# Causal masks as 32-token diagonal blocks on column quarters, in a two-attention transformer block on eight cores

### What is the reference?

```python
# attention A, 256 tokens
scores = einsum('bqhd,bkhd->bhqk', q, k) * scale + slopes * rel
scores = where(pos_k <= pos_q, scores, -1e30)
out = einsum('bhqk,bkhd->bqhd', softmax(scores), v) @ Wout.T
...
# feed-forward: base product plus top-2 of 8 low-rank experts
result = x @ W_base.T + b_base
delta  = einsum('bner,eor->bno', h * route_w, B)
...
# attention B on the same (4, 256, 512): q, k, v with biases, scores / sqrt(16), causal, softmax, then Wo and bo
x = x + A(layernorm(x)); x = x + F(layernorm(x))
x = x + B(layernorm(x)); x = x + F(layernorm(x))
```

### What was edited?

Each mask becomes a step of its own in the schedule, behind the score matmuls of its bank. It no longer covers the whole 128 tokens: only the 32x32 blocks on the diagonal are masked by matmuls, each of 32 identity columns on one 32-column quarter of the array. The other blocks that a query must not see are hidden through contracted rows: HIDE_ROWS goes from 2 to 6, in attention A too, where the rows fit among those already contracted. "s" and "st" may hold three banks each where they held two. The scheduler's lengths are 0.27 us for a bank's scores and 0.1 or 0.07 us for its mask, mask steps count as quarter work, one PACE value goes from 1.0 to 0.9, and the SHIFT table is new, so that the order of all steps is computed anew.

```diff
-ALIBI_ROWS, PEAK_ROWS, HIDE_ROWS = 6, 3, 2
+BLOCK = 32
+ALIBI_ROWS, PEAK_ROWS, HIDE_ROWS = 6, 3, 2 * (P // BLOCK - 1)
...
-                add("s", (l, t, n), "PE", (0.54, 0.41)[t] if l == A else (0.43, 0.37)[t], landed, take="s")
-                add("s_max", (l, t, n), "DVE", 0.61, [("s", l, t, n)], give="s")
+                add("s", (l, t, n), "PE", 0.27, landed, take="s")
+                add("s_mask", (l, t, n), "PE", 0.1 if t == EARLY else 0.07, [("s", l, t, n)])
+                add("s_max", (l, t, n), "DVE", 0.61, [("s_mask", l, t, n)], give="s")
...
-                add("st", (l, t, n), "PE", (0.53, 0.4)[t] if l == A else (0.66, 0.45)[t], [("peak_rows", l, t, g)], take="st")
+                add("st", (l, t, n), "PE", 0.27, [("peak_rows", l, t, g)], take="st")
+                add("st_mask", (l, t, n), "PE", 0.1 if t == EARLY else 0.07, [("st", l, t, n)])
...
-PACE = ((15.0, 0.83), (30.0, 1.0), (1000.0, 0.83))
+PACE = ((15.0, 0.83), (30.0, 0.9), (1000.0, 0.83))
...
-MOST = {"s": 2, "st": 2, "products": 2, "turns": 2, "pv": 2}
+MOST = {"s": 3, "st": 3, "products": 2, "turns": 2, "pv": 2}
...
-    return 1 if step[0] == "pv" else 2 if step[:2] == ("s", B) else 0
+    return 1 if step[0] in ("pv", "s_mask", "st_mask") else 2 if step[:2] == ("s", B) else 0
...
-                if l == A:
-                    ins = pe.matmul(dst[:, :, keys - P:], eye, mask_s[t].rearrange("p (j k) -> p j k", j=1).broadcast_to([P, columns, P]),
-                                    start=False, stop=True, skip_group_check=True)
-                else:
-                    mask = mask_s[t][:, own(t)].rearrange("p (j k) -> p j k", j=1).broadcast_to([P, columns, OWN])
-                    at_ = keys - P + own(t).start
-                    for side in range(0, P, OWN):
-                        ins = pe.matmul(dst[side:side + OWN, :, at_:at_ + OWN], eye[:, own(t)], mask,
-                                        start=False, stop=True, skip_group_check=True, tile_position=(0, side))
-                ins.then_inc(S["s"], 1)
+            def s_mask(l, t, n):
+
+                columns, keys = columns_per_bank(l, t), (t + 1) * P
+                dst = bank("s", l, t, n).rearrange("p (j k) -> p j k", j=columns)
+                for side in range(0, P, queries(l)):
+                    for b in range(0, queries(l), BLOCK):
+                        at_ = b if l == A else own(t).start + b
+                        keys_of = slice(keys - P + at_, keys - P + at_ + BLOCK)
+                        ins = pe.matmul(dst[side + b:side + b + BLOCK, :, keys_of], eye[:, at_:at_ + BLOCK],
+                                        mask_s[t][:, at_:at_ + BLOCK].rearrange("p (j k) -> p j k", j=1).broadcast_to([P, columns, BLOCK]),
+                                        start=False, stop=True, skip_group_check=True, tile_position=(0, side + b))
+                ins.then_inc(S["s_mask"], 1)
...
-                tokens = slice(0, P) if l == A else own(t)
-                pe.matmul(dst[:, 0:per * nq].rearrange("p (e q) -> p e q", e=per), eye,
-                          mask_st[t][:, tokens].rearrange("p (e q) -> p e q", e=1).broadcast_to([P, per, nq]),
-                          start=False, stop=True, skip_group_check=True).then_inc(S["st"], 1)
+
+            def st_mask(l, t, n):
+
+                per, nq = heads_per_bank(l, t), queries(l)
+                dst = bank("st", l, t, n)[:, 0:per * nq].rearrange("p (e q) -> p e q", e=per)
+                first = 0 if l == A else own(t).start
+                for b in range(0, nq, BLOCK):
+                    at_ = first + b
+                    ins = pe.matmul(dst[at_:at_ + BLOCK, :, b:b + BLOCK], eye[:, at_:at_ + BLOCK],
+                                    mask_st[t][:, at_:at_ + BLOCK].rearrange("p (e q) -> p e q", e=1).broadcast_to([P, per, BLOCK]),
+                                    start=False, stop=True, skip_group_check=True, tile_position=(0, at_))
+                ins.then_inc(S["st_mask"], 1)
...
-                act.wait_ge(*done("st", l, t, n))
+                act.wait_ge(*done("st_mask", l, t, n))
...
-                dve.wait_ge(*done("s", l, t, n))
+                dve.wait_ge(*done("s_mask", l, t, n))
...
+    hide_k, hide_q = np.zeros((2, HIDE_ROWS, 2, P), np.float32)
+    for t, p in enumerate(positions):
+        place = np.argsort(np.argsort(p[::BLOCK])).repeat(BLOCK)
+        for b in range(1, P // BLOCK):
+            r = t * (P // BLOCK - 1) + b - 1
+            hide_k[r, t] = np.where(place == b, 1.0, 0.0)
+            hide_q[r, t] = np.where(place < b, -(2.0 ** 100), 0.0)
```

More of the change, by code:

```diff
@@ L177, in work @@
                 landed = [("spread", l, i, K, 2) for i in range(t + 1)] + [("spread", *queries_of(l, t), Q, 2), ("in", "rows", 0) if l == A else ("load", LOAD_OF["rows"])]
-                add("s", (l, t, n), "PE", (0.54, 0.41)[t] if l == A else (0.43, 0.37)[t], landed, take="s")
-                add("s_max", (l, t, n), "DVE", 0.61, [("s", l, t, n)], give="s")
+                add("s", (l, t, n), "PE", 0.27, landed, take="s")
+                add("s_mask", (l, t, n), "PE", 0.1 if t == EARLY else 0.07, [("s", l, t, n)])
+                add("s_max", (l, t, n), "DVE", 0.61, [("s_mask", l, t, n)], give="s")
                 g = n * per // GH
-                add("st", (l, t, n), "PE", (0.53, 0.4)[t] if l == A else (0.66, 0.45)[t], [("peak_rows", l, t, g)], take="st")
-                add("exp", (l, t, n), "ACT", 0.49, [("st", l, t, n)] + [("pv", *quad_of(*e)) for e in before(exps, (l, t, n), PT_RING)], give="st")
+                add("st", (l, t, n), "PE", 0.27, [("peak_rows", l, t, g)], take="st")
+                add("st_mask", (l, t, n), "PE", 0.1 if t == EARLY else 0.07, [("st", l, t, n)])
+                add("exp", (l, t, n), "ACT", 0.49, [("st_mask", l, t, n)] + [("pv", *quad_of(*e)) for e in before(exps, (l, t, n), PT_RING)], give="st")
             for g in range(GROUPS):
@@ L273, in result_of @@
     return step[:UNIT[step[0]]] if step[0] in UNIT else step
-RINGS = ("st", "exp", "pv", "o_copy", "o_turn", "o_norm", "peak_pieces", "peak_turn", "peak_copy", "peak_rows", "load", "in", "w_high", "late_high", "w_low", "bias_pieces")
+RINGS = ("st", "st_mask", "exp", "pv", "o_copy", "o_turn", "o_norm", "peak_pieces", "peak_turn", "peak_copy", "peak_rows", "load", "in", "w_high", "late_high", "w_low", "bias_pieces")
 OF_K_OR_Q = ("qk_bias", "qk", "qk_out", "qk_power", "qk_norm", "turn", "lift", "piece_high", "piece_rest", "piece_mid", "piece_low", "spread")
[L280 to L287, removed]
[3 rows of a table removed]
[L291 to L315, removed]
[4 rows of a table removed]
-         54.2, ('xt', 1, 0): 86.2, ('xt', 1, 1): -97.0, ('xt_copy', 0, 0): 27.6, ('xt_copy', 0, 1): -78.9, ('xt_copy', 1, 0): -38.8, ('xt_copy',
-         1, 1): -4.2, ('xt_high', 1, 0): 1.4, ('xt_high', 1, 1): -3.2, ('xt_low', 1, 1): 6.3}
@@ new lines @@
+SHIFT = {('at', 0, 0): -7.1, ('at', 0, 1): 3.7, ('at', 1, 1): -14.1, ('at_copy', 0, 0): 60.6, ('at_copy', 0, 1): 347.9, ('at_copy', 1, 1): -8.2,
+         ('at_low', 0, 0): -145.6, ('at_low', 0, 1): -5.9, ('bias_pieces',): 11.5, ('exp', 0, 0): 212.0, ('exp', 0, 1): 185.9, ('exp', 1, 0):
+         -5.6, ('exp', 1, 1): 98.1, ('ffn', 0, 0): -2.6, ('ffn', 0, 1): -162.7, ('ffn', 1, 1): -47.8, ('ffn_low', 0, 0): 61.9, ('ffn_low', 0, 1):
+         21.5, ('ffn_low', 1, 1): 161.4, ('ffn_out', 0, 0): -16.5, ('ffn_out', 0, 1): 5.9, ('ffn_out', 1, 1): -102.6, ('ffn_rest', 0, 0): 12.8,
+         ('ffn_rest', 0, 1): -39.1, ('ffn_rest', 1, 1): -91.5, ('h', 0, 0): 6.7, ('h', 0, 1): 28.0, ('h', 1, 1): 89.7, ('hwt', 0, 0): -1.7,
+         ('hwt', 0, 1): -5.8, ('hwt', 1, 1): -7.7, ('hwt_copy', 0, 0): -154.9, ('hwt_copy', 0, 1): 43.3, ('hwt_copy', 1, 1): 124.8, ('in',):
+         -19.9, ('late_high', 'base', 0): -93.1, ('late_high', 'base', 1): 97.5, ('late_high', 'base', 2): 2.6, ('late_high', 'base', 3): -31.1,
+         ('late_high', 'v_b', 0): -37.2, ('late_high', 'v_b', 1): 87.3, ('late_high', 'v_b', 2): -34.0, ('late_high', 'v_b', 3): -92.5, ('lift',
+         0, 0, 0): -52.6, ('lift', 0, 0, 1): -19.5, ('lift', 0, 1, 0): -32.7, ('lift', 0, 1, 1): -36.9, ('ln1_norm', 0, 0): -12.9, ('ln1_norm',
[3 rows of a table added]
+         0, 1): 16.1, ('ln2_stats', 1, 1): 173.8, ('load',): 13.7, ('o_copy', 0, 1): 2.4, ('o_copy', 1, 0): 97.3, ('o_copy', 1, 1): 41.7,
+         ('o_norm', 0, 0): 31.9, ('o_norm', 0, 1): -12.6, ('o_norm', 1, 1): 148.6, ('o_turn', 0, 1): -59.3, ('o_turn', 1, 1): 42.7, ('peak_copy',
+         0, 0): 139.5, ('peak_copy', 0, 1): 51.1, ('peak_copy', 1, 0): 43.9, ('peak_copy', 1, 1): 8.8, ('peak_pieces', 0, 0): 186.9,
+         ('peak_pieces', 0, 1): 22.6, ('peak_pieces', 1, 0): 17.8, ('peak_pieces', 1, 1): 28.2, ('peak_rows', 0, 0): 21.2, ('peak_rows', 0, 1):
+         143.9, ('peak_rows', 1, 0): -0.9, ('peak_rows', 1, 1): -167.4, ('peak_turn', 0, 0): -0.1, ('peak_turn', 0, 1): 25.4, ('peak_turn', 1,
```

(43 more changed lines are left out.)

### Where does the old version spend its time?

How to read it: one execution, slowest core, us unless ns; L and a number is a source line. 1 busy time by engine, 2 the same in 40 slices (tenths; PEclk the granted TensorE clock), 3 DMA queues, 4 the chain that set the end, 5 groups by cost and what they waited for, 6 DMA issues and landing times.

```text
span 139.9 us, 3161 instructions; the slowest of 8 cores (138.7 to 139.9 us)
## 1 busy us (share of the span) xinstructions
PE 124.4 (89%) x1177; PEld 81.9 (59%) x1178; DVE 84.0 (60%) x182; ACT 55.8 (40%) x133; POOL 45.9 (33%) x104
## 2 busy tenths in 40 slices
PE   6799999793979989879999989989999997999780
PEld 2254445341546658558887666979966665753650
DVE  4612776879975997576765786752385930135332
ACT  3030037994014644636872044053201347930310
POOL 2200111287252894876410160630026440000500
PEclk9999999999599999999999999999999999999997
DMA  4899983789575561554475524344771000000001
GB/s 119 208 324 280 230 363 114 200 205 245 153 168 106 154 154 35 165 184 139 137 116 167 176 52 172 99 112 124 201 207 39 10 2 9 5 0 0 5 0 75
DMA packets 12334, 18.38 MB, mean 131 GB/s; under 512 B 2031, under 2 KB 7799, under 8 KB 11895
## 3 DMA queue, kind: packets, MB, share of 16 engines
q1 hardware_dynamic: 11886, 18.09, 46.5%
q10 hardware_dynamic: 432, 0.07, 0.3%
HBM read 12.32 MB, written 0.26 MB: 90 GB/s over the span
## 4 chain that ended last, share of the span: by engine, by line
PE 49%; DMA 18%; SPq 11%; DVE 9%; ACT 4%; issue 3%; POOL 2%; ACTq 1%; POOLq 0%
SPq L641 11%; PE ps_pool L753 8%; PE ps_pool L718 8%; PE ps_pool L700 6%; PE ps_pool L709 6%; DMA w_base<-wbase 5%; PE ps_pool L847 5%; PE ps_pool L902 4%; DMA w_low<-wlow 4%; PE ps_pool L823 3%; DMA x<-tokens 3%; PE ps_pool L889 2%; DMA w_qkv<-wqkv 2%; PE ps_pool L915 2%; DMA tri<-const 2%
## 5 line engine op out<-in xcount | busy, mean ns | idle before, releaser
L1174 DVE TENSOR_REDUCE pm<-ps_pool 128x2 f32<-128x512 f32 (+1 forms) x36 | 23.0, 682 | 3.8 <-PE ps_pool L795 1.9
L1009 ACT ACTIVATE pt<-ps_pool 128x512 f32<-128x512 f32 x36 | 20.4, 614 | 9.6 <-PE ps_pool L826 6.5
L709 PE MATMUL ps_pool<-w_qkv,xt 128*128 128x512 f32 x48 | 21.5, 594 | 0.0
L709 PEld LDWEIGHTS ps_pool<-w_qkv,xt 128*128 128x128 f32 x48 | 8.6, 190 | 9.2 <-issue 8.6
L790 PE MATMUL ps_pool<-kt_a,qt_a 112*128 112x128 bf16 (+1 forms) x64 | 9.8, 267 | 3.0 <-issue 2.3
L753 PEld LDWEIGHTS ps_pool<-xt,w_qkv 128*128 128x128 f32 x96 | 11.0, 192 | 1.7 <-issue 1.7
L753 PE MATMUL ps_pool<-xt,w_qkv 128*128 128x128 f32 x96 | 11.4, 276 | 0.7 <-ACT xt L936 0.7
L826 PE MATMUL ps_pool<-masks 128*128 128x256 bf16 (+1 forms) x36 | 11.2, 310 | 0.0
L996 ACT ACTIVATE nmt<-ps_pool 24x128 bf16<-24x128 f32 (+1 forms) x16 | 4.2, 260 | 17.3 <-PE ps_pool L809 17.3
L847 PE MATMUL ps_pool<-pt,v 128*17 128x128 f32 (+1 forms) x384 | 10.4, 247 | 0.0
L944 ACT ACTIVATE qf<-ps_pool,bias_t 128x128 f32<-128x128 f32 x16 | 6.0, 450 | 10.5 <-PE ps_pool L700 10.5
(11 more groups left out here) (121 smaller groups left out, 243.7 us busy)
## 6 DMA issues: line engine op xcount, KB each, us to landing
w_qkv<-wqkv SPq DMA_DIRECT2D x12, 256.0 KB, 3.4
w_qkv<-wqkv SPq DMA_DIRECT2D x2, 1024.0 KB, 11.4
kt_a<-pieces_t SPq DMA_DIRECT2D x12, 128.0 KB, 2.4
qt_a<-pieces_t SPq DMA_DIRECT2D x12, 128.0 KB, 2.5
kt_b<-pieces_t SPq DMA_DIRECT2D x12, 128.0 KB, 2.4
w_qkv<-wk_first SPq DMA_DIRECT2D x4, 256.0 KB, 6.8
...
w_base<-wbase SPq DMA_DIRECT2D x4, 256.0 KB, 3.8
```

The source lines that it names most:

```text
L709: ins = pe.matmul(bank(*unit), a[:, c, :], w[:, c, :], start=c == 0, stop=c == KC - 1)
L1009: nc.scalar.activation(pt[:, k % PT_RING, :], bank("st", l, t, n), ACT.Exp, scale=HD ** -0.5).then_inc(S["exp"], 1)
L1174: nc.vector.tensor_reduce(pm[:, unit_no[(l, t)], columns * n:columns * (n + 1)], bank("s", l, t, n).rearrange("p (j k) -> p j k", j=column ...
```

### What were the times without the change?

| | |
|---|---|
| median time of 3 runs | 142.97 us |
| time of the profiled execution | 141.74 us |
| its span on the slowest core | 139.9 us |
| TensorE matmul busy | 124.4 us (89%), 1177 instructions |
| VectorE busy | 84.0 us (60%) |
| ScalarE busy | 55.8 us (40%) |
| GpSimd busy | 45.9 us (33%) |
| chain that ended last, PE's share | 49% |
| chain, share of DMA and of the SyncE queue | 18% and 11% |
| mask matmuls: L826 (st), L795 (s of A), L801 (s of B) | 36, 24, 24 |

### What did the forecast say?

The prediction took TensorE to bound the kernel from the scores to the tail. About 4.1 us saved by masks less 3.2 us for mode changes gave 0.9 us net, so 142.1 us against 142.97, range 139.2 to 145.2 us.

### Faster or slower?

Change in run time: +0.98%.

The changed kernel took 144.7 us (median of 7 runs, 143.64 to 144.91) where the kernel before took 143.09 us: a ratio of 1.0098 with a 95% interval of 1.0055 to 1.0141, slower by about 1%. The forecast was 142.1 us, a small gain.

The account below looks back on a forecast made before the run.

Parts of the forecast that it names:

- That TensorE bounds the kernel where the change acts: From scores to tail, TensorE's slices stand at eight to ten tenths; the change is worth PE time removed less added.
- What the masks save: Quarter masks save 1.9 us on 16 wide and 1.4 us on 32 narrow masks in attention A; together about 4.1 us.
- Attention B's share of the saving: In attention B, 4 wide score-transposed masks save 0.4 us, 8 narrow ones 0.4 us, the score masks next to nothing.
- What the changes of array mode cost: Around runs of masks, a change costs about 0.09 us, a round trip 0.18; 18 extra round trips cost 3.2 us.
- The prediction's way to a slower kernel: Mask runs stay single: 50 round trips cost 9 us against 4.1 saved, about 147 us; chance 0.16 of over 2% slower.

### Why was the prediction wrong?

**The main cause.** With the short quarter masks in attention A (four matmuls of 64 or 128 columns, each on a 32-column quarter of TensorE) the engine's granted clock falls from 2.4 to 1.2 GHz (0.50) for up to 13.7 us, on some cores and not on others, and the time is that of the slowest of 8 cores. In the profile of the changed kernel the two cores that stood at 0.50 for 13.7 us took 53.6 and 54.0 us from attention A's first score to attention B's first product; the two that never fell there took 49.0 and 51.2 us. In later runs, on one chip, the form of the masks was changed and the new order kept. Over the cores that stayed clear of the 0.81 level, the short masks had a mean clock of 0.968 and a mean span of 138.9 us. Wide masks, each one matmul over all 128 tokens as in the kernel before, had 0.996 and 136.8 us; wide ones in attention A alone had 0.996 and 137.1 us. Masks that stay on quarters but stream as many columns as the wide ones had 0.997. The kernel before had 138.5 us there. With short quarter masks in the order of the kernel before, the clock stood at 0.50 for up to 30.7 us, and no core had a span under 146 us where the cores of the kernel before that were clear of 0.81 had 138.6 us.

The Trainium skill's page "TensorE: Matmul & The Clock Gate", in "What's actually happening", says that the array's clock is set by how busy it has recently been, and that its idle level is 1.2 GHz. The traces agree in the level, 0.50, and in the direction: fewer streamed columns, lower clock. They add that an engine shown busy all the time can be at the lower level, as core 1 is from 41.5 to 55 us.

**The step that failed** is that the sum held no term for the clock: it took the durations of rows at full clock and let them stand for the changed kernel, with a gain of 0.9 us. In its place the runs show stretches at 0.50 and at 0.81. For the slowest core of the changed kernel's profile, an estimate of what they cost, stage by stage: 4.6 us in attention A at 0.50 (2.4 us, if it is held against the other core that did not fall); 2.7 us ahead of A's first score, where the clock stood at 0.81 from 14 us on, against the 32.6 us of a core with wide masks in the same order (two cores of the changed kernel that had the full clock there, in a later run, took 32.7 and 32.3 us); and 0.7 us in B's products, again at 0.81. That is 5.8 to 8.0 us of a span of 143.1 us. The 135.1 us that are left when 8.0 are taken off are put together from several cores, and no core of the changed kernel measured them. Against the slowest core of the kernel before (139.9 us) it is 3.2 us longer: 0.7 us ahead of the scores, 1.4 us in attention A, 0.7 us in B's products and 0.4 us behind them.

**That TensorE bounds the kernel where the change acts** was right at 0.81 and only half right at full clock. These are attention A and its feed-forward, from first score to B's first product, on one core each that kept the full clock there: the changed kernel, wide masks in its order, quarter masks as long as the wide ones in its order, and, from another chip, the kernel before (from:to, length, then busy us of PE, TensorE's matmuls, of PEld, its weight loads, and of VectorE, ScalarE and GpSimd, then granted clock, DMA share, GB/s):

```profile
33.90:84.70 50.80, 46.80 (x661) 32.84 (x659) 37.67 (x93) 22.67 (x58) 24.00 (x51) 1.00 0.55 133
32.60:82.70 50.10, 47.77 (x516) 34.82 (x516) 38.42 (x94) 23.45 (x59) 23.94 (x51) 1.00 0.56 144
32.90:84.60 51.70, 50.73 (x660) 34.38 (x660) 38.49 (x94) 23.33 (x59) 23.98 (x51) 1.00 0.52 144
34.40:85.70 51.30, 47.62 (x516) 34.56 (x516) 37.59 (x94) 23.38 (x58) 24.35 (x51) 1.00 0.50 133
```

The short masks take 3.9 us of busy time off TensorE against the long ones, and the stage becomes only 0.9 us shorter; TensorE is not busy for 4.0 us of it, of which 2.8 us are waits for VectorE (1.2 us for a maximum, 1.0 us for `at_l`) and for a transfer of k (0.6 us).

**What the masks save** was about right in TensorE's time: in attention A 3.3 us were forecast, of 4.1 us in all, and 3.9 us less of busy time were measured. In the kernel's time it arrives where the clock is lower: among cores held at 0.81 the quarter masks as long as wide ones took 153.1 us and the short ones 148.3 us, 4.8 us, or 4.8 x 0.81 = 3.9 us if it were all TensorE's at full clock. Over the cores clear of 0.81, where the falls come on top, the same two had 138.4 and 138.9 us. Attention B's share of the saving, put at 0.8 us, did not show in either direction: with wide masks in A alone the mean span was 137.1 us, with wide masks in both 136.8 us.

**What the changes of array mode cost** was right for one and wrong in number and in total. In the changed kernel four score matmuls of 128 columns, followed by a quarter mask, hold PE for 0.33 us where they held it for 0.22 us, and the mask with its way back takes 0.17 us:

```profile
38.63 0.40 PE L797 MATMUL ps_pool<-kt_a,qt_a 112*128 112x128 bf16 x4
38.96 0.24 PE L809 MATMUL ps_pool<-masks 128*32 128x128 bf16 x4
39.13 0.40 PE L797 MATMUL ps_pool<-kt_a,qt_a 112*128 112x128 bf16 x4
```

The kernel before, with a wide mask behind four score matmuls of 128 columns:

```profile
42.83 0.39 PE L823 MATMUL ps_pool<-qt_a,kt_a 112*128 112x128 bf16 x4
43.05 0.38 PE L826 MATMUL ps_pool<-masks 128*128 128x512 bf16 x1
43.27 0.38 PE L790 MATMUL ps_pool<-kt_a,qt_a 112*128 112x256 bf16 x2
```

So the change into quarters costs about 0.11 us where 0.09 was forecast (this core was at 2.4 GHz there), and a bank with its mask alone takes 0.50 us against 0.44 us for the wide pair in the kernel before: a quarter mask alone loses even where it replaces 512 columns. The prediction had 18 extra round trips, 36 changes. By the order of steps that the kernel's scheduler computes, the new order has 105 changes where the same order with wide masks has 52, so 53 are extra (the kernel before has 36 in all). The forecast cost was 3.2 us. Measured with equal columns, the 53 cost 1.6 us of span on cores at full clock and 3.4 us on cores at 0.81. At 0.11 us each they would be 5.8 us, so most of that does not show in the span at full clock: more changes than forecast cost less there than forecast. The Trainium skill's "TensorEngine Tiling (Array Packing)", in "Key Properties", says that a change of tiling mode drains the engine; the 0.11 us agrees.

The prediction's way to a slower kernel, 9 us for 50 round trips against 4.1 us saved, was put at about 147 us; its own terms give 147.9 us. The kernel did come out slower, but by the clock, which that way does not name.

**The gain that the prediction did not have** is the new order. With wide masks, so without any column saved, the new order with three score banks of each kind took 136.8 us of span where the kernel before took 138.5 us on the same chip, and 137.4 against 138.6 us on another. Its first score starts at 32.6 us on a core that kept its clock, where the kernel before starts it at 34.4 us on one that did.

**What a core that keeps its clock gains** is more than the 0.9 us forecast. On the chip of the comparisons the two cores of the changed kernel with the highest clocks, 0.988 and 0.995, had spans of 137.7 and 136.5 us, 1.4 us less in the mean than the cores of the kernel before; over the 56 cores of the runs that gave 144.7 us, the line through span and clock gives 2.7 us less at a clock of 0.985. That 144.7 us lies within the forecast's range of 139.2 to 145.2 us is luck: a gain that was put too low and a loss that was not in the sum.

**What is not settled** is how much of the 0.81 level belongs to the change, and with it whether the change by itself makes the kernel slower. In the runs that gave 144.7 us each of the 56 cores of the change had a clock of 0.979 or less, and all eight of the profiled run stood at 0.81 for 15 us or more; the profiled kernel before had no such stretch. In the later runs, on two chips, the level came on some pairs of cores of every kernel, the kernel before included, and stayed to the end. So the 3.4 us that it cost the slowest core may be the change's or the chip's. Without them that core would have a span of about 139.7 us, an estimate, level with the 139.9 us of the kernel before; and in the later runs on one chip the cores clear of 0.81 had 138.9 us with the change and 138.5 us without. The falls to 0.50 thus explain why the gain of the order was lost, and not by themselves why 1.6 us more were. That the long falls in attention A come with the short masks is shown: they came on a core that never stood at 0.81, from 38.2 to 48.4 us, and went with longer streams. Why one core falls and another does not is open. A filler of other matmuls that keeps the clock up beside the short masks was not tried.
